# Second attention of a decoder kernel: the second batch's transposes in words of their own, its split and staged in two groups behind the second and the third unit's maxima

## The chip, the cores and the metric

The kernel runs as one program on one core of a Trainium2 chip. The metric is the device time of one execution in microseconds (us), lower is better; several runs are summed up by their median.

## What is computed

A decoder of two layers over x of 2 x 512 x 256 (two batches, b = 0 and 1), with layer normalisation behind each of its six parts. The change lies in the fourth part, the self-attention of the second layer, called the second attention here. Cut to it, the reference is:

```python
x = _layernorm(x + _L0_ffn_ref(x, ...))        # mixture of experts, ahead of it
# second attention: 16 heads of 16 dimensions, 512 keys, no projections
q = x * rotation_params; k = x * entangle_params; v = x      # per head and dimension
attn = softmax(einsum('bhid,bhjd->bhij', q, k) / 4)
x = _layernorm(x + einsum('bhij,bhjd->bhid', attn, v))
x = _layernorm(x + _L1_xattn_ref(x, ctx_1024, ...))          # third attention, behind it
x = _layernorm(x + _L1_ffn_ref(x, ...))
```

## The kernel before, in words

All five engines run instruction streams of their own, written out by hand; they meet at semaphores, and each does its work strictly in the written order. That order, not a planner, sets what comes when.

An attention (`attention`, one function for each engine) runs over 8 units of 4 heads (`quad` in the code), four units for each batch. For each unit TensorE computes the scores twice: as rows (`row_piece`, L539, queries on partitions; 16 matmuls of 512 columns, two of them fill one double bank `row_double`), from which VectorE takes the maxima (`maxima`, L1044, 8 reductions of one double each, then five small instructions L1051 to L1059 that turn the maxima and cut them into three bf16 parts), and transposed (`score_piece`, L551, keys on partitions), with the negated maxima as additional rows of the queries' stack. ScalarE makes exponentials of the transposed scores (L1462), and TensorE multiplies them with the values (`value_round`, L562). The maxima travel from VectorE through DRAM into the stack; SyncE issues these DMAs (`max_rows`, L1839 and L1842).

There are two double banks for row scores: a row score of double n waits until VectorE has reduced double n - 2 (`row_free`). TensorE runs its row scores ahead: the first unit's 16 and `LEAD` = 12 of the second unit's stand in front of the first transposed score; after that one transposed score, one row score of the next unit and at times a value round alternate. Doubles 14 and 15, the last two of the second unit, are so computed between the first four transposed scores. The first transposed score of a unit waits for that unit's maxima in the stack (`negm_in`).

Queries and keys enter as three bf16 parts each, for accuracy. In the second attention they come from the transposed rows `xT`: TensorE transposes x (`transpose_by_dim`), ScalarE copies it to `xT` (`half_by_dim`, L1391), VectorE makes the first two parts (`split`, L852, L854 and L861: a scaled bf16 copy, the rest, its bf16 copy), and GpSimd the third (`third`, L1676). A split of keys and one of queries for a batch b and a half c of the dimensions is one group; there are four groups, numbered 2b + c. SyncE copies each group's parts into the stacks of keys and queries, with 12 DMAs (`stacks_of_group`, `stage`, L1812); the first group of the first batch is staged by ScalarE and SyncE apart (L1544, L1994). The units 0 to 3 use groups 0 and 1, the units 4 and 5 group 2, the units 6 and 7 group 3.

The first batch's split stands ahead of the attention (`split_half(0)`). The second batch's (`split_half(1)`, 12 instructions of VectorE) is handed to VectorE's `attention` as `second_half` and stands between the first and the second unit's maxima. On GpSimd its thirds stand behind the copies of values of units 0 and 1 (`place`, L1628). On SyncE group 2 is staged between the first and the second unit's max rows, group 3 between the second's and the third's. The exponentials are kept in a ring of eight tiles (`weights`), four of which lie in `xT`; so ScalarE waits ahead of the fifth exponential until all groups' rests are made (`first_weights_free`, a count of `rest_ready`). On SyncE each later unit's output is stored (`store_out`, L1852 and L1855) after the max rows of the unit two further on, and VectorE inverts the sums of unit q after the maxima of unit q + 3 (`invert_spread`, L1065).

The third attention is the same loop with the same sizes (512 keys, 8 units); its splits all come ahead of it.

Of the kernel before, what the change touches and what calls it, by code (L numbers as in the profile page):

```python
# [28 lines left out]
B, T, D = 2, 512, 256  # L29
# [67 lines left out]
def decoder(nc, a, out):  # L97
    with ExitStack() as ctx:
# [75 lines left out]
        def kparts(i, keys):  # L174
            return pbf[:, 3 * DC * N + i * DC * keys:3 * DC * N + (i + 1) * DC * keys]
# [31 lines left out]
        ys = [pool4[:, 1024 + i * D:1024 + (i + 1) * D] for i in range(YS_RING)]  # L207
        yg = [upper[:, i * D:(i + 1) * D] for i in range(2 * TT)]
        positions = idx8[:, 0:2 * TT]
        late_rests = [upper[:, 6144 + i * T:6144 + (i + 1) * T] for i in range(4)]  # L210
        masked = [probs[0:2], probs[2:4]]

# [605 lines left out]
        def _(dve):  # L818
# [211 lines left out]
                    cols = slice(c * N + b * T, c * N + (b + 1) * T)  # L1030
                    split(bank()[:, :], [p[:, cols] for p in qparts], QK_SCALE, qparts_ready, of_bank=True)
            keys0(1)
            def attention(i, keys, ln, second_half=lambda: None):

                sm = att_sems[i]
                doubles = QH * TJ * keys // 1024
                columns = QH * TJ // doubles

                def maxima(quad):

                    for d in range(doubles):
                        n = quad * doubles + d
                        dve.wait_ge(sm["row_full"], n + 1)
                        dve.tensor_reduce(negmax[:, d * columns:(d + 1) * columns],  # L1044
                                          row_double[n % 2].rearrange("p (c n) -> p c n", c=columns), X_AXIS, ALU.max,
                                          negate=True).then_inc(sm["row_free"], 1)
                    dve.wait_ge(sm["row_free"], (quad + 1) * doubles)
                    if quad >= 2:
                        dve.wait_ge(sm[f"negm_stored{quad % 2}"], 16 * (quad // 2))
                    part = [negparts[quad % 2][:, k * NM:(k + 1) * NM] for k in range(3)]  # L1050
                    step(dve.transpose(negmax_t[:, :], negmax[:, :]))  # L1051
                    sync()
                    step(dve.tensor_copy(part[0], negmax_t[:, :]))
                    sync()
                    step(dve.tensor_tensor(negres[:, :], negmax_t[:, :], part[0], ALU.subtract))
                    sync()
                    step(dve.tensor_copy(part[1], negres[:, :]))
                    sync()
                    dve.tensor_tensor(part[2], negres[:, :], part[1], ALU.subtract).then_inc(sm["negm_ready"], 1)  # L1059

                def invert_spread(quad):

                    dve.wait_ge(sm[f"out_stored{quad % 2}"], 32 * (quad // 2 + 1))
                    sums = sums_spread[:, quad * (SPREAD // 2):(quad + 1) * (SPREAD // 2)]
                    dve.reciprocal(sums, sums).then_inc(sm["inverted"], 1)  # L1065

                def invert(first, n):

                    sums = head_sums[i][:, 3 * T + first:3 * T + first + n]
                    dve.reciprocal(sums, sums).then_inc(sm["inverted"], 1)  # L1070

                maxima(0)
                second_half()
                maxima(1)
                for quad in range(1, QUADS):
                    if quad + 1 < QUADS:
                        maxima(quad + 1)
                    if quad >= 2:
                        invert_spread(quad - 2)
                layernorm_start(add_bank)  # L1080
                half_normalised(ln, 0)
                for par in range(2):
                    dve.wait_ge(sm[f"out_stored{par}"], 32 * QUADS // 2)
                for q in range(4):
                    invert(q * P, P)
# [193 lines left out]
                                             xt_(t), ALU.mult, ALU.add).then_inc(combined, 1)  # L1279
                    dve.wait_ge(combined, n + 1)  # L1280

            def split_half(b):

                dve.wait_ge(act_free, mark["xT3", b])
                for c in range(DC):
                    cols = slice(c * N + b * T, c * N + (b + 1) * T)
                    split(xT[:, cols], [kparts(j, N)[:, cols] for j in range(3)], rotent[:, DC + c:DC + c + 1], kparts_ready,
                          late_rests)
                    split(xT[:, cols], [p[:, cols] for p in qparts], rot_scaled[:, c:c + 1], qparts_ready, late_rests)

            layernorm_start(combine)
            half_normalised(2, 0)
            row_stats(TJ, combine)
            split_half(0)
            for t in range(TJ + 1, TT):
                row_stats(t, combine)
            half_moments(1)
            half_normalised(2, 1)
            attention(1, T, 3, lambda: split_half(1))

            def take_queries(b):

# [76 lines left out]
        def _(act):  # L1379
# [146 lines left out]
            def half_by_dim(half):  # L1526

                roots(2, half)
                for t in range(half * TJ, (half + 1) * TJ):
                    transposed(xT[:, :], t)  # L1530

            def half_values(half):

# [13 lines left out]
            half_values(0)  # L1547
            half_by_dim(1)
            half_values(1)
            attention(1, T, 3, RESTS_BEFORE + 4 * DC)  # L1550

# [54 lines left out]
        def _(pool):  # L1608
# [8 lines left out]
                presets[0] += 1  # L1617
                pool.wait_ge(ones_ready, 2 * presets[0])

            def attention(i, keys, second_half=lambda: None):  # L1620

                sm, pieces = att_sems[i], keys // P
                each = QH * pieces * HD
# [22 lines left out]
                pool.wait_ge(values_ready, VALUE_TILES[i][0])  # L1646
                place(0)
                place(1)
                second_half()
                for quad in range(2, QUADS):  # L1650
                    if quad == QUADS // B:
                        pool.wait_ge(values_ready, VALUE_TILES[i][1])
                    place(quad)
                    if quad % 2 == 0 and quad >= 4:
                        normalise(quad // 2 - 2, 1)
                normalise(2, 1)
# [87 lines left out]
            half_by_dim(0)  # L1744
            preset()

            def thirds_of_half(b):

                for c in range(DC):
                    cols = slice(c * N + b * T, c * N + (b + 1) * T)  # L1750
                    third([kparts(j, N) for j in range(3)], cols, kparts_ready, late_rests)
                    third(qparts, cols, qparts_ready, late_rests)

            thirds_of_half(0)
            half_by_dim(1)
            attention(1, T, lambda: thirds_of_half(1))
            for b in range(B):
                for c in range(DC):
                    third(qparts, slice(c * N + b * T, c * N + (b + 1) * T), qparts_ready)
# [23 lines left out]
        def _(sp):  # L1783
# [41 lines left out]
                sp.dma_start(qstack[EXTRA:KROWS, b * H * T:(b + 1) * H * T],  # L1825
                             a["q_rows"][:, b * H * T:(b + 1) * H * T]).then_inc(rows_loaded[b], 16)

            def collect(i, half_free=lambda turn: None, late_stacks=lambda b: None):

                sm = att_sems[i]  # L1830
                half_rows = lambda quad: slice(quad % 2 * 64, quad % 2 * 64 + 64)
# [37 lines left out]
                    sp.dma_start(head_sums[i][half_rows(quad), group_cols(quad)],  # L1869
                                 scr.unsqueeze(1).to_broadcast([QH, HD, T])).then_inc(sm[f"inverse_in{quad // 2}"], 16)  # L1870

                max_rows(0)
                late_stacks(0)
                max_rows(1)
                late_stacks(1)
                for quad in range(1, QUADS):
                    if quad + 1 < QUADS:
                        max_rows(quad + 1)
                    if quad == 2 and i == 0:
                        for g in range(HALVES_OF_HEADS):  # L1880
                            sp.wait_ge(k_staged[g], 2 * STAGED)
                    if quad >= 2:
                        return_inverse(quad - 2)
                    store_out(quad - 1)
                    if quad >= 4:
                        half_free(quad - 4)
# [123 lines left out]
                sp.dma_start(ctxT1[:, at:at + S2],  # L2010
                             a["ctxT_dim"][c * P:(c + 1) * P, b * S2:(b + 1) * S2]).then_inc(ctx_in, 16)

            collect(1, context_part, lambda b: stacks_of_group(DC + b))
            for i, name in ((0, "Wq"), (3, "Wc")):
                sp.dma_start(sbk(slot(i)), chunked(a[f"x1_{name}"])).then_inc(wmat_in, 16)
            for g in range(HALVES_OF_HEADS):
# [90 lines left out]
```

## Time and profile before

| | |
|---|---|
| three runs, us | 1030.43, 1032.23, 1032.44; median 1032.23 |
| the profiled execution, us | 1031.82, of which the span from first to last instruction 1030.0 |
| mean granted TensorE clock | 0.909 of full speed |
| busy share of the span | PE 86%, DVE 67%, ACT 42%, POOL 16% |

PE is TensorE's matmuls, DVE VectorE, ACT ScalarE, POOL GpSimd, SPq the DMA queue of SyncE. Times in rows count from the start of the span. A granted clock of 1.00 is the upper of TensorE's two levels (2.4 GHz), 0.50 the lower (1.2 GHz). The second attention runs from about 608 to 736 us, the third from about 802 us.

### The profile page before, as it was taken

The page shows a single profiled execution, that of the slowest core. Times are in us where ns is not written, and L with a number is a line of the kernel's source. Part 1 is how long each engine was busy: PE and PEld are TensorE (multiplying, and loading weights), DVE is VectorE, ACT ScalarE, POOL GpSimd, SP SyncE. Part 2 cuts the span into 40 slices and gives each one's busy share as a digit, 9 for nine tenths or more (in the row PEclk, how much of TensorE's full clock was granted, in tenths as well). Part 3 has the DMA queues.
Part 4 walks back from the last instruction along what each step waited for, and adds up shares of the span by engine and source line. Part 5 has one row for each costly group of instructions (what it writes and reads, how often), then busy time and mean ns, then how long its engine had stood idle before and what let it go on. Part 6 is the DMA issues. An engine that isn't in the chain of part 4 may idle for free. (4 is left out here: it accounts for less than half of the span.)

```text
span 1030.0 us, 12035 instructions
## 1 busy us (share of the span) xinstructions
PE 887.3 (86%) x4054; PEld 403.7 (39%) x4054; DVE 694.7 (67%) x1142; ACT 433.2 (42%) x833; POOL 161.6 (16%) x194
## 2 busy tenths in 40 slices
PE   6988988899999988998999935999786799976896
PEld 2565653122222225555666611222232122234563
DVE  4667877788888626315661389887377788747965
ACT  0200321388888981222222321777522177752222
POOL 2200122000000000662111141000114000011211
PEclk9986998599999998999999955999898599988998
DMA  8780077300003249212111352212322000110001
GB/s 280 195 270 7 13 162 155 60 2 7 14 14 115 75 160 349 85 24 67 47 42 36 106 123 63 70 26 68 98 71 58 9 10 26 26 38 1 1 0 41
DMA packets 76885, 77.56 MB, mean 75 GB/s; under 512 B 26806, under 2 KB 62216, under 8 KB 76424
## 3 DMA queue, kind: packets, MB, share of 16 engines
q1 hardware_dynamic: 73324, 70.78, 24.5%
q0 software_dynamic: 2640, 5.26, 1.6%
q10 hardware_dynamic: 864, 0.79, 0.3%
q8 instruction: 33, 0.54, 0.2%
q14 instruction: 24, 0.20, 0.1%
HBM read 40.11 MB, written 10.19 MB: 49 GB/s over the span
## 5 line engine op out<-in xcount | busy, mean ns | idle before, releaser
L1044 DVE TENSOR_REDUCE negmax<-row_banks 128x1 f32<-128x1024 f32 (+1 forms) x256 | 300.9, 1215 | 64.3 <-PE row_banks L539 64.2
L539 PE MATMUL row_banks<-arena 100*128 100x512 bf16 (+1 forms) x512 | 210.2, 432 | 49.7 <-DVE negmax L1044 28.8
L551 PE MATMUL act_bank<-arena 99*128 99x512 bf16 x512 | 193.1, 391 | 7.0 <-DMA arena<-max_scr 3.6
L539 PEld LDWEIGHTS row_banks<-arena 100*128 100x128 bf16 (+1 forms) x512 | 48.0, 101 | 220.3 <-DVE negmax L1044 156.6
L325 PE MATMUL row_banks<-arena,parts 128*128 (+1 forms) x324 | 92.3, 425 | 0.5 <-ACT parts L1415 0.5
L1462 ACT ACTIVATE pool<-act_bank 128x512 f32<-128x512 f32 x128 | 70.8, 598 | 51.5 <-PE act_bank L551 51.3
L1462 ACT ACTIVATE pool<-act_bank,maskbias 128x512 f32<-128x512 f32 x128 | 81.3, 688 | 17.1 <-PE act_bank L551 17.0
L1462 ACT ACTIVATE xT<-act_bank,maskbias 128x512 f32<-128x512 f32 x128 | 80.7, 690 | 10.4 <-PE act_bank L551 9.8
L551 PEld LDWEIGHTS act_bank<-arena 99*128 99x128 bf16 x512 | 49.1, 99 | 83.3 <-ACT pool L1462 25.7
L1462 ACT ACTIVATE xT<-act_bank 128x512 f32<-128x512 f32 x128 | 70.2, 606 | 17.6 <-PE act_bank L551 17.5
L562 PE MATMUL out_bank<-xT,arena 128*32 128x512 f32 x512 | 68.2, 605 | 2.2 <-ACT xT L1462 2.2
L562 PE MATMUL out_bank<-pool,arena 128*32 128x512 f32 x512 | 69.5, 615 | 0.3
L325 PEld LDWEIGHTS row_banks<-arena,parts 128*128 128x128 f32 x324 | 54.5, 191 | 16.3 <-issue 12.0
L325 PE MATMUL row_banks<-xT,wmat 128*128 128x512 f32 x96 | 47.5, 654 | 11.8 <-DMA wmat<-in_ret_qk 8.9
L1248 DVE TENSOR_TENSOR pool<-row_banks,pool 128x512 f32<-128x512 f32 x23 | 15.9, 691 | 59.5 <-PE row_banks L325 59.5
L1628 POOL COPY arena<-arena 128x256 f32<-128x256 f32 (+1 forms) x24 | 11.7, 494 | 250.4 <-PE out_bank L562 245.6
L325 PE MATMUL act_bank<-arena,parts 128*128 x92 | 43.4, 594 | 1.1 <-ACT parts L1489 1.1
L900 DVE TENSOR_TENSOR x<-row_banks,x 128x256 f32<-128x256 f32 x48 | 19.9, 414 | 35.6 <-PE row_banks L325 25.2
L1494 ACT ACTIVATE pool<-act_bank 128x512 f32<-128x512 f32 x23 | 13.7, 597 | 69.0 <-PE act_bank L325 69.0
L1676 POOL TENSOR_TENSOR parts<-pool,parts 128x512 bf16<-128x512 f32 (+1 forms) x22 | 25.5, 1161 | 102.3 <-DVE parts L861 102.3
L1422 ACT COPY arena<-act_bank 128x256 f32<-128x256 f32 x16 | 6.0, 372 | 79.0 <-PE act_bank L325 79.0
L1734 POOL DMA_INDIRECT y_scr<-pool,targets x23 | 23.1, 1006 | 98.3 <-DVE pool L1253 90.0
(217 smaller groups left out, 1205.2 us busy)
## 6 DMA issues: line engine op xcount, KB each, us to landing
arena<-parts SPq DMA_DIRECT2D x138, 128.0 KB, 2.4
arena<-in_w SPq DMA_DIRECT2D x26, 512.0 KB, 6.4
arena<-parts SPq DMA_DIRECT2D x24, 256.0 KB, 7.6
arena<-wmat SPq DMA_DIRECT2D x28, 128.0 KB
xs_scr<-in_zeros SPq DMA_DIRECT2D x1, 2944.0 KB, 12.7
parts<-xs_scr SPq DMA_DIRECT2D x23, 128.0 KB, 2.0
arena<-in_table SPq DMA_DIRECT2D x4, 512.0 KB, 7.8
arena<-in_ctxT SPq DMA_DIRECT2D x1, 2048.0 KB, 13.3
```

The costliest lines, as they stand in the source:

```text
L325: last = pe.matmul(dst, l, r, start=(i == 0), stop=(i == len(pairs) - 1))
L539: last = pe.matmul(row_double[double % 2][:, half * 512:(half + 1) * 512], qstack[0:row_rows, u * T + t * P:u * T + (t + 1) * P], kstack[0 ...
L551: pe.matmul(act_bank[n % NS][:, :], kstack[0:KROWS - 1, keys_at(u, k * P, P)], qstack[0:KROWS - 1, u * T:(u + 1) * T], start=True, stop=Tr ...
L562: last = pe.matmul(out_bank[h * VW:(h + 1) * VW, :], quad_values[quad % 2][:, at:at + VW], weights[(quad * steps + k * QH + h) % 8], start ...
L900: emptied(dve.tensor_tensor(xt_(t), bank()[:, 0:D], xt_(t), ALU.add))
L1044: dve.tensor_reduce(negmax[:, d * columns:(d + 1) * columns], row_double[n % 2].rearrange("p (c n) -> p c n", c=columns), X_AXIS, ALU.max, ...
L1248: emptied(dve.tensor_tensor(hs[j % 2], bank()[:, :], hs[j % 2], ALU.mult))
L1462: act.activation(weights[n % 8], act_bank[n % NS][:, :], ACT.Exp, bias=maskbias[:, at:at + 1] if i == 0 else 0.0).then_inc(sm["probs_ready ...
L1494: emptied(act.activation(hs[j % 2], bank()[:, :], ACT.Silu))
L1628: pool.tensor_copy(quad_values[quad % 2].rearrange("p (x two) -> p x two", two=2)[:, 0:each, 0], values[:, quad * each:(quad + 1) * each]) ...
L1676: pool.tensor_tensor(p[2][0:n, cols], ring[thirds[0] % len(ring)][0:n, :], p[1][0:n, cols], ALU.subtract).then_inc(ready, 1)
L1734: pool.indirect_dma_start(y_scr[:, :], bass.IndirectOffsetOnAxis(ap=targets[:, j:j + 1], axis=0), ys[j % YS_RING], None).then_inc(ys_store ...
```

## The change

The copies of the second batch's transposed rows go to `second_xT`, 1024 words a partition in `upper` that hold gathered expert outputs until then, instead of `xT`. ScalarE's wait ahead of the fifth exponential now counts the first batch's four splits only. The functions handed to `attention` (VectorE, GpSimd) and `collect` (SyncE) are called behind every unit and do one group each: group 2 behind the second unit's maxima (VectorE), its first two value copies (GpSimd) and its max rows (SyncE), group 3 behind those of the third unit. The other calls of `attention` and `collect` hand in nothing.

```diff
+        second_xT = upper[:, 0:DC * T]
@@ VectorE
-            def attention(i, keys, ln, second_half=lambda: None):
+            def attention(i, keys, ln, behind=lambda quad: None):
...
-                maxima(0)
-                second_half()
-                maxima(1)
+                for quad in range(2):
+                    maxima(quad)
+                    behind(quad)
                 for quad in range(1, QUADS):
                     if quad + 1 < QUADS:
                         maxima(quad + 1)
+                        behind(quad + 1)
                     if quad >= 2:
                         invert_spread(quad - 2)
...
-            def split_half(b):
+            def split_group(b, c):
                 dve.wait_ge(act_free, mark["xT3", b])
-                for c in range(DC):
-                    cols = slice(c * N + b * T, c * N + (b + 1) * T)
-                    split(xT[:, cols], ...)
-                    split(xT[:, cols], ...)
+                cols = slice(c * N + b * T, c * N + (b + 1) * T)
+                src = second_xT[:, c * T:(c + 1) * T] if b else xT[:, cols]
+                split(src, ...)
+                split(src, ...)
...
-            split_half(0)
+            split_group(0, 0)
+            split_group(0, 1)
...
-            attention(1, T, 3, lambda: split_half(1))
+            attention(1, T, 3, lambda quad: split_group(1, quad - 1) if quad in (1, 2) else None)
@@ ScalarE
-                    transposed(xT[:, :], t)
+                    transposed(second_xT if half else xT[:, :], t % TJ)
...
-            attention(1, T, 3, RESTS_BEFORE + 4 * DC)
+            attention(1, T, 3, RESTS_BEFORE + 2 * DC)
@@ GpSimd
                 place(0)
                 place(1)
-                second_half()
+                behind(1)
                 for quad in range(2, QUADS):
...
                     place(quad)
+                    behind(quad)
...
-            attention(1, T, lambda: thirds_of_half(1))
+            attention(1, T, lambda quad: thirds_of_group(1, quad - 1) if quad in (1, 2) else None)
@@ SyncE
-                max_rows(0)
-                late_stacks(0)
-                max_rows(1)
-                late_stacks(1)
+                for quad in range(2):
+                    max_rows(quad)
+                    late_stacks(quad)
                 for quad in range(1, QUADS):
                     if quad + 1 < QUADS:
                         max_rows(quad + 1)
+                        late_stacks(quad + 1)
...
-            collect(1, context_part, lambda b: stacks_of_group(DC + b))
+            collect(1, context_part, lambda quad: stacks_of_group(DC + quad - 1) if quad in (1, 2) else None)
```

## Rows read from the trace of the kernel before

**Rows 1.** The page's slices: granted TensorE clock in 40 slices, in tenths.
```profile
PEclk9986998599999998999999955999898599988998
```

**Rows 2.** Waits of TensorE, 600 to 720 us: us in total, times, longest us.
```profile
PE row_banks L539 <- DVE negmax L1044: 14.2, 10, 10.1
```

**Rows 3.** Timeline of VectorE, entry of the second attention: start us, us, instruction.
```profile
625.70 0.48 DVE L852 TENSOR_SCALAR parts<-xT,rotent 128x512 bf16<-128x512 f32 x1
626.21 0.75 DVE L854 SCALAR_TENSOR_TENSOR arena<-xT,rotent,parts 128x512 f32<-128x512 f32 x1
...
627.85 1.52 DVE L854 SCALAR_TENSOR_TENSOR arena<-xT,rot_scaled,parts 128x512 f32<-128x512 f32 x1
...
629.75 0.48 DVE L852 TENSOR_SCALAR parts<-xT,rotent 128x512 bf16<-128x512 f32 x1
...
634.58 7.05 DVE L1044 TENSOR_REDUCE negmax<-row_banks 128x2 f32<-128x1024 f32 x6
```

**Rows 4.** Timeline of TensorE, second attention; in brackets the idle time before.
```profile
635.85 2.17 PE L539 MATMUL row_banks<-arena 96*128 96x512 bf16 x4 [10.11 <-DVE negmax L1044]
...
640.16 0.63 PE L551 MATMUL act_bank<-arena 99*128 99x512 bf16 x1
...
647.37 0.39 PE L539 MATMUL row_banks<-arena 96*128 96x512 bf16 x1
...
659.44 0.39 PE L539 MATMUL row_banks<-arena 96*128 96x512 bf16 x1 [0.52 <-DVE negmax L1044]
...
671.63 0.39 PE L539 MATMUL row_banks<-arena 96*128 96x512 bf16 x1 [0.62 <-DVE negmax L1044]
```

**Rows 5.** Timeline of TensorE, entry of the third attention.
```profile
819.17 0.63 PE L551 MATMUL act_bank<-arena 99*128 99x512 bf16 x1
...
827.25 0.38 PE L539 MATMUL row_banks<-arena 96*128 96x512 bf16 x1
...
839.31 0.39 PE L539 MATMUL row_banks<-arena 96*128 96x512 bf16 x1 [0.51 <-DVE negmax L1044]
```

**Rows 6.** Timeline of VectorE, entry of the third attention.
```profile
813.58 7.06 DVE L1044 TENSOR_REDUCE negmax<-row_banks 128x2 f32<-128x1024 f32 x6
...
822.90 1.22 DVE L1044 TENSOR_REDUCE negmax<-row_banks 128x2 f32<-128x1024 f32 x1 [0.56 <-PE row_banks L539]
...
825.17 1.22 DVE L1044 TENSOR_REDUCE negmax<-row_banks 128x2 f32<-128x1024 f32 x1
...
838.03 3.48 DVE L1044 TENSOR_REDUCE negmax<-row_banks 128x2 f32<-128x1024 f32 x3
```

**Rows 7.** Windows: stretch, us, busy PE, PEld, DVE, ACT, POOL, granted clock, DMA, GB/s.
```profile
592.00:594.00 2.00, 0.00 (x0) 0.00 (x0) 1.27 (x6) 0.79 (x4) 0.49 (x1) 0.94 0.05 8
...
466.00:469.00 3.00, 0.03 (x1) 0.00 (x0) 2.56 (x5) 0.00 (x0) 0.97 (x1) 1.00 0.75 63
469.00:472.00 3.00, 2.70 (x12) 2.21 (x13) 0.47 (x2) 0.37 (x1) 1.94 (x2) 1.00 0.62 203
...
640.00:644.50 4.50, 4.50 (x12) 1.47 (x11) 3.54 (x4) 2.64 (x5) 0.00 (x0) 0.50 0.00 0
645.50:650.00 4.50, 4.50 (x28) 1.18 (x28) 4.05 (x7) 2.77 (x7) 0.00 (x0) 1.00 0.07 13
...
819.20:825.50 6.30, 6.30 (x18) 1.69 (x20) 5.09 (x10) 5.01 (x8) 0.00 (x0) 0.50 0.01 3
...
167.00:170.00 3.00, 1.50 (x6) 0.34 (x6) 3.00 (x4) 0.00 (x0) 0.00 (x0) 1.00 0.56 87
170.50:173.50 3.00, 2.19 (x5) 0.39 (x6) 3.00 (x4) 0.00 (x0) 0.00 (x0) 0.50 0.85 96
```

**Rows 8.** Timeline of SyncE's DMA queue: start us, us, line, DMAs issued.
```profile
627.32 1.88 SPq L1842 DMA_DIRECT2D arena<-max_scr  x3
629.24 7.70 SPq L1812 DMA_DIRECT2D arena<-parts  x12
```

**Rows 9.** Timeline of GpSimd, the first third of the second batch.
```profile
627.50 1.32 POOL L1676 TENSOR_TENSOR parts<-arena,parts 128x512 bf16<-128x512 f32 x1 [11.51 <-DVE parts L861]
```

More of the change, by code:

```diff
@@ L1280, in combine @@
                     dve.wait_ge(combined, n + 1)
-            def split_half(b):
+            def split_group(b, c):
                 dve.wait_ge(act_free, mark["xT3", b])
-                for c in range(DC):
-                    cols = slice(c * N + b * T, c * N + (b + 1) * T)
-                    split(xT[:, cols], [kparts(j, N)[:, cols] for j in range(3)], rotent[:, DC + c:DC + c + 1], kparts_ready,
-                          late_rests)
-                    split(xT[:, cols], [p[:, cols] for p in qparts], rot_scaled[:, c:c + 1], qparts_ready, late_rests)
+                cols = slice(c * N + b * T, c * N + (b + 1) * T)
+                src = second_xT[:, c * T:(c + 1) * T] if b else xT[:, cols]
+                split(src, [kparts(j, N)[:, cols] for j in range(3)], rotent[:, DC + c:DC + c + 1], kparts_ready,
+                      late_rests)
+                split(src, [p[:, cols] for p in qparts], rot_scaled[:, c:c + 1], qparts_ready, late_rests)
             layernorm_start(combine)
@@ L1618, in preset, with attention @@
                 pool.wait_ge(ones_ready, 2 * presets[0])
-            def attention(i, keys, second_half=lambda: None):
+            def attention(i, keys, behind=lambda quad: None):
                 sm, pieces = att_sems[i], keys // P
@@ L1745, in _, with thirds_of_group @@
             preset()
[L1747 to L1754, printed above, removed]
+            def thirds_of_group(b, c):
+                cols = slice(c * N + b * T, c * N + (b + 1) * T)
+                third([kparts(j, N) for j in range(3)], cols, kparts_ready, late_rests)
+                third(qparts, cols, qparts_ready, late_rests)
+            thirds_of_group(0, 0)
+            thirds_of_group(0, 1)
             half_by_dim(1)
-            attention(1, T, lambda: thirds_of_half(1))
+            attention(1, T, lambda quad: thirds_of_group(1, quad - 1) if quad in (1, 2) else None)
             for b in range(B):
@@ L1826, in query_rows, with collect @@
                              a["q_rows"][:, b * H * T:(b + 1) * H * T]).then_inc(rows_loaded[b], 16)
-            def collect(i, half_free=lambda turn: None, late_stacks=lambda b: None):
+            def collect(i, half_free=lambda turn: None, late_stacks=lambda quad: None):
                 sm = att_sems[i]
```

## The prediction

> **What bounds the kernel now.** One core runs one long dependent program, so I look for the stretch that the change touches and ask which wait ends last there. The first view is the page's line of granted clocks in 40 slices of 25.75 us [rows 1]: two neighbouring slices, about 592 to 644 us, stand at 5, that is at the lower of TensorE's two levels (1.2 of 2.4 GHz). That is the entry of the second attention, the edited code. The second view, who waited for whom on TensorE between 600 and 720 us [rows 2], gives one large item: the row-score matmuls (L539) waited 14.2 us for the maxima of VectorE (L1044), 10.1 us of it in one piece. The third is the order in time of both engines there [rows 3, 4]. VectorE ends the first unit's maxima, then runs the twelve instructions of the second batch's split from 625.70 to 634.58 (8.88 us), and only then reduces the second unit's rows. TensorE has two double banks for row scores, so a double can be computed only when the one two before it is reduced; it stands for 10.11 us until 635.85 and issues its first transposed score at 640.16.
>
> The fourth view is the third attention of the same kernel, which runs the same loop with the same sizes and no split in it [rows 5, 6]. It shows what is left when the split is taken out, and I use it as the ruler. From 646 us on TensorE never waits longer than about 0.6 us for VectorE: the unit after the one at 659.44 reaches the same point at 671.63, 12.19 us later [rows 4]. Whatever is won or lost by 659.44 is therefore carried to the end.
>
> **The change, part by part.** *Own words for the transposes.* The second batch's transposed rows go to other SBUF words, of the same size, so the four copies of ScalarE cost what they cost. ScalarE's exponentials, which overwrite the old place from the fifth piece on, then need wait only for the first batch's splits. Before, the splits were over long before the first exponential, so by itself this is worth nothing; it allows the rest.
>
> *The first unit's maxima are followed by the second unit's at once.* VectorE turns to the second unit at 625.70 [rows 3]. In the third attention it turns at 813.58 and the first transposed score starts at 819.17, 5.59 us later [rows 5, 6]. This includes the round of the maxima through DRAM, whose three last issues take until 629.20 [rows 8] and which runs on the same queue in both attentions. So the first score comes at 625.70 + 5.59 = 631.29 and not at 640.16: 8.87 us earlier.
>
> *The first group goes behind the second unit's maxima.* In the third attention the last of these reductions starts at 822.90, and the next unit's first one at 825.17, 6.00 us after the first score [rows 5, 6]; here that is 637.29. Now six split instructions stand in between. Their price is 4.05 us, the first group of before (625.70 to 629.75); the second group took 629.75 to 634.58 = 4.83 us [rows 3]. The two differ in one instruction: the first subtraction takes 0.75 us, the ones after it 1.52 us, with GpSimd's 1.32 us subtraction running beside them [rows 3, 9]. A group that stands alone starts with GpSimd quiet, as the first group did, so I take 4.05 and keep 4.83 for the range. VectorE is then at 641.34, reduces one double (1.22 us [rows 6]) and frees TensorE at 642.56. Without the split TensorE would be at this row score, the ninth of the unit, 8.08 us after the first score (827.25 less 819.17 [rows 5]): at 639.37. It waits 3.2 us, and up to about 1.6 us more if the clock has risen early and it arrives sooner; the release at 642.56 stays where it is.
>
> *The second group goes behind the third unit's maxima.* From that row score the third attention's VectorE needs 10.78 us (827.25 to 838.03 [rows 5, 6]) until the unit's maxima are written: 642.56 + 10.78 = 653.34, plus 4.05 is 657.39, plus a third of 3.48 us for one reduction is 658.55. TensorE would come to its ninth row score 12.06 us after the last one, less the 0.51 us that it waits there [rows 5]: at 654.11. It waits 4.4 us and resumes at about 658.6, where before it resumed at 659.44 [rows 4].
>
> So at one clock the sum is 658.6 - 659.44 = **-0.8 us**; with 4.83 us for each group it is -0.8 + 2 x 0.78 = +0.7 us. The 8.87 us won at the entry come back as two waits, 3.2 us and 3.9 us longer than without splits, and as 0.87 us by which the ruler is slower over its first nine pieces than before was (8.08 against 640.16 to 647.37 = 7.21 us [rows 4, 5]). VectorE's work is only moved; what stays hidden behind it are the two doubles that TensorE can run ahead.
>
> *The clock.* In place of one idle stretch at a time when the clock was low anyway, there are two, of 3 to 5 us and of 4.4 us, in the middle of a run at full clock. After such gaps I expect the lower level. Of the same row-score matmuls at full clock with gaps between them, busy half of 167 to 170 us, the clock is 0.50 from 170.5 on; an idle stretch that begins at 592 us lowers it before 594 (mean 0.94). Against it stands one gap: 466 to 469 us, with almost no matmul, and 1.00 again in 469 to 472 [rows 7]. The Trainium skill ("TensorE: Matmul & The Clock Gate", section "Why this matters for your kernels") advises against idle gaps between bursts of matmuls in mid-kernel, because the clock then falls back. By that rule both waits lower the clock and the sum is the +4.0 below; by the gap at 466 us neither does and it stays at -0.8.
>
> What a fall costs comes from rows at both levels. After TensorE goes over to unbroken work at 640.16 the clock is still 0.50 up to 644.5 and 1.00 from 645.5 on [rows 4, 7]: some 4.8 us. In the third attention it is low beyond 825.5, over 6.3 us after 819.17 [rows 5, 7], and the nine pieces then take 0.87 us more: roughly half of the extra low time is lost, as half the clock should. So a fall costs about 4.8 / 2 = 2.4 us, between 1.5 us (an estimate: 3 us of low clock, where the fall comes late) and 3.4 us. Two falls: -0.8 + 4.8 = **+4.0 us**.
>
> *The queues.* SyncE issues the third stack's twelve DMAs (7.70 us [rows 8]) behind the second unit's max round instead of in front of it, and the fourth stack's behind the third unit's. GpSimd's thirds for the last group stand behind one more copy, which waits for the first unit's output, done by about 650, before they are wanted. The later stack issues end near 665 (657 + 7.7), and the store of the first unit's output stands behind them. VectorE asks for it after the fourth unit's maxima, at 670 to 674. I cost the queues at nothing; without that cover VectorE, and TensorE with it, would wait 1 to 3 us.
>
> **The sum.** The profiled execution took 1031.82 us (span 1030.0, 1.8 around it), 0.4 us under the median 1032.23 of the runs shown. 1031.82 - 0.8 + 4.8 = 1035.8 us.
>
> **Rivals.** (1) Neither wait lowers the clock: 1031.0. This is the case on the other side: it decides at the two waits, from the point where a gap of 3 to 4.5 us is passed at full clock. The gap at 466 us speaks for it, the stretch at 167 us against it, and that one has the same matmuls. Chance 0.12. (2) Only one wait does, the second more likely, since the first can come soon after a rise and be as short as 3.2 us: -0.8 + 2.4, 1033.4. Chance 0.20. (3) The splits are hidden wholly, since VectorE idles some 0.5 us at several doubles of each unit: then only the ruler counts, 8.87 - 0.87 = 8 us less, 1023.8. Against it: TensorE is released by the reduction that stands behind the split in program order, and has two doubles of lead, not four. Chance 0.04. (4) The queue of SyncE becomes late: the output store lands behind the fourth stack and VectorE waits for it; 1 to 3 us on top of the forecast, about 1037.8. For it: twelve issues stand in front. Against it: 2 us of slack at the least by the sum above. Chance 0.06. (5) The change doesn't do what it says, since the first score waits for something else (the max round or the first stack): then the entry stays near 640, the two waits come on top and the time is about 8 us longer. The third attention's 5.59 us speak against it. Chance 0.01.
>
> **How the numbers follow.** The forecast has the chance 0.57. About 0.2%, or 2.1 us, is what a measurement of this kernel can tell from no change. Faster by more than that: rival 3 and a little of rival 1, 0.06. Within it: rivals 1 and 2 and the low end of the forecast (two short falls, about +2), 0.32. Slower: the rest, 0.62. The range for 8 in 10 goes from rival 1, 1030.8, to the forecast with two long falls or with a late queue, 1037.8.
>
> **What would show each step.** First transposed score 5.6 us after VectorE's turn to the second unit, near 631.3; a wait of TensorE for VectorE of 3 to 5 us at the ninth row score of the first unit, near 642.6, and of 4.4 us in the second unit, near 658.6 or 2 to 3 us later; each split group at 4.05 us; a granted clock of 0.50 for some us behind each wait; from there units of 12.2 us as before. A clock that stays at 1.00 through both waits makes the forecast wrong by 4.8 us; waits much shorter than these would mean that VectorE's split is hidden after all.

## The result, and the profile after

| | kernel before | changed kernel |
|---|---|---|
| first comparison, median of 5 runs, us | 1032.44 (1030.43 to 1033.49) | 1038.33 (1034.56 to 1040.95) |
| its ratio, 95% interval | | 1.0054 [1.0028, 1.0080] |
| second comparison, 35 and 12 runs | 1033.17 (1030.09 to 1039.83) | 1038.04 (1034.88 to 1040.63) |
| its ratio, 95% interval | | 1.0041 [1.0023, 1.0059] |
| profiled execution, us | 1031.82 | 1038.48 (span 1036.7) |

The change makes the kernel slower, by 0.5% in the first comparison and 0.4% in the second; 0.39% was forecast (1035.8 on 1031.82). The first median, 1038.33, lies 0.5 us above the range.

The timeline of VectorE at the entry of the second attention, changed kernel (start us, us, instruction; every line number is a few higher than before). It answers to [rows 3].

```profile
627.46 7.05 DVE L1045 TENSOR_REDUCE negmax<-row_banks 128x2 f32<-128x1024 f32 x6
...
638.97 0.48 DVE L853 TENSOR_SCALAR parts<-arena,rotent 128x512 bf16<-128x512 f32 x1
639.49 0.75 DVE L855 SCALAR_TENSOR_TENSOR arena<-arena,rotent,parts 128x512 f32<-128x512 f32 x1
...
641.13 1.52 DVE L855 SCALAR_TENSOR_TENSOR arena<-arena,rot_scaled,parts 128x512 f32<-128x512 f32 x1
...
643.03 3.55 DVE L1045 TENSOR_REDUCE negmax<-row_banks 128x2 f32<-128x1024 f32 x3
...
656.68 0.48 DVE L853 TENSOR_SCALAR parts<-arena,rotent 128x512 bf16<-128x512 f32 x1
...
660.74 2.35 DVE L1045 TENSOR_REDUCE negmax<-row_banks 128x2 f32<-128x1024 f32 x2
```

The whole stage begins 1.76 us later than before (627.46 for 625.70), which happened ahead of the changed code. Each group stands alone and takes 4.06 us (638.97 to 643.03, 656.68 to 660.74), with the short first subtraction of 0.75 us. The timeline of TensorE there, where brackets hold the idle time before, answers to [rows 4].

```profile
633.04 0.63 PE L552 MATMUL act_bank<-arena 99*128 99x512 bf16 x1
...
644.30 0.39 PE L540 MATMUL row_banks<-arena 96*128 96x512 bf16 x1 [3.88 <-DVE negmax L1045]
...
662.01 0.61 PE L540 MATMUL row_banks<-arena 96*128 96x512 bf16 x1 [4.58 <-DVE negmax L1045]
675.73 0.39 PE L540 MATMUL row_banks<-arena 96*128 96x512 bf16 x1 [0.62 <-DVE negmax L1045]
```

Where one gap of 10.11 us stood, there are two waits, of 3.88 and 4.58 us, both for VectorE's reductions. The windows of the changed kernel (columns as in [rows 7]) show the clock around them:

```profile
638.00:640.50 2.50, 2.43 (x14) 0.47 (x12) 2.29 (x8) 1.56 (x3) 0.00 (x0) 1.00 0.05 10
640.50:644.20 3.70, 0.00 (x0) 0.00 (x0) 3.63 (x6) 0.62 (x2) 2.33 (x2) 1.00 0.17 35
645.00:648.00 3.00, 3.00 (x12) 0.39 (x11) 1.58 (x2) 1.14 (x2) 0.00 (x0) 0.50 0.72 190
648.50:657.00 8.50, 8.50 (x49) 2.58 (x48) 7.12 (x11) 6.70 (x13) 0.42 (x1) 1.00 0.29 78
658.00:661.50 3.50, 0.00 (x0) 0.00 (x0) 3.43 (x5) 0.13 (x1) 1.92 (x2) 1.00 0.05 6
662.00:665.00 3.00, 2.98 (x12) 0.63 (x12) 2.31 (x2) 1.19 (x2) 0.06 (x1) 0.50 0.72 193
665.50:675.00 9.50, 9.50 (x56) 2.89 (x52) 7.46 (x12) 7.00 (x14) 0.42 (x1) 1.00 0.34 95
```

TensorE goes into both waits at 1.00 and works at 0.50 after them, for some 3.4 us each time: 12 matmuls in 3.0 us at 645 and at 662, 49 in 8.5 us between. From the end of the first unit's maxima the third unit's ninth row score comes after 675.73 - 627.46 = 48.27 us, before after 671.63 - 625.70 = 45.93 us: the changed stage costs **2.34 us** in this profile. The span is 6.7 us longer. Of the rest, 1.76 us were lost ahead of the stage and 2.6 us behind it, in code that the change doesn't touch; the runs below say how far these belong to it.

SyncE's queue, changed kernel, answers to [rows 8]: the two stores of the first unit's output and sums (L1856, L1859) stand behind the fourth stack and are issued at 667.96 and 668.60.

```profile
642.44 7.96 SPq L1816 DMA_DIRECT2D arena<-parts  x12
...
660.18 7.73 SPq L1816 DMA_DIRECT2D arena<-parts  x12
667.96 0.60 SPq L1856 DMA_DIRECT2D arena<-wmat  x1
668.60 0.60 SPq L1859 DMA_DIRECT2D gnsum<-wmat  x1
```

VectorE's inversion, which needs both, starts 5.75 us after the second is issued, right behind the small instructions of the fourth unit's maxima, so the late stores delay nobody here:

```profile
674.35 0.24 DVE L1066 RECIPROCAL gnsum<-gnsum 128x16 f32<-128x16 f32 x1
```

### The profile page after: what moved, and what is told of

It is laid out like the page before. It is cut to its first block and busy times, and to the rows that moved or that the text cites. A ratio compares the mean times of both kernels' runs of the same rounds, so it can differ in the third digit from the quotient of the medians.

```text
span 1036.7 us, 12037 instructions
## 1 busy us (share of the span) xinstructions
PE 893.2 (86%) x4054; PEld 404.8 (39%) x4054; DVE 693.4 (67%) x1142; ACT 433.4 (42%) x833; POOL 161.4 (16%) x194
```

## The experiments

Twelve runs, each with one profile. **Stage** is counted on VectorE from the end of the first unit's maxima to the first inversion of sums: 44.55 us before, 46.89 us in the changed kernel. Being inside one execution, it doesn't see what happens elsewhere. Ratios are against the kernel before on the same chip.

| run | stage, us | against before | ratio of times, 95% interval |
|---|---|---|---|
| changed kernel, first profile | 46.89 | +2.34 | 1.0054 [1.0028, 1.0080] |
| again | 48.44 | +3.89 | 1.0041 [1.0023, 1.0059] |
| words | 44.55 | 0.00 | 1.0015 [0.9998, 1.0032] |
| ctrl | 44.56 | +0.01 | 0.9994 [0.9984, 1.0004] |
| fill | 43.79 | -0.76 | 1.0027 [1.0014, 1.0041] |
| fill2 | 43.78 | -0.77 | 1.0003 [0.9993, 1.0013] |
| one | 45.83 | +1.28 | 1.0018 [1.0001, 1.0034] |
| both | 46.72 | +2.17 | 1.0032 [1.0020, 1.0044] |
| none | 38.98 | -5.57 | 0.9960 [0.9947, 0.9974] |
| keep | 43.22 | -1.33 | 1.0001 [0.9992, 1.0010] |
| quarters | 43.82, next unit 13.39 | +0.48 with that unit | 1.0024 [1.0011, 1.0038] |
| long | one later unit and a bit: +5.27 | +5.27 | 1.0056 [1.0037, 1.0074] |
| short | the same: +1.84 | +1.84 | 1.0029 [1.0015, 1.0043] |

**What belongs to the change at all: again, words, ctrl.** *Again* is the changed kernel, unaltered.

> The changed kernel once more, unaltered. The stage is counted on VectorE from the end of the first unit's maxima to the first inversion of sums: 44.55 us before (625.70 to 670.25), 46.89 us after (627.46 to 674.35). Theory F (the two new waits of TensorE each lower its clock, and nothing else belongs to the change): the stage is again 46.9 us with a granted clock of 0.50 behind both waits; the 1.75 us lost ahead of the stage and the 2.6 us lost behind it are falls of the clock elsewhere and differ in a new profile, by up to 2 us each. Rival L (the change costs something elsewhere too, by its new words or its order): 1.75 us ahead and 2.6 us behind the stage come again, within 0.3 us, and the time stays 5.9 us above the kernel before.

Both waits and both falls came again, but the stage was 48.44 us: the second fall lasted longer. The timeline of TensorE and a window of this run:

```profile
661.94 0.61 PE L540 MATMUL row_banks<-arena 96*128 96x512 bf16 x1 [4.57 <-DVE negmax L1045]
677.20 0.39 PE L540 MATMUL row_banks<-arena 96*128 96x512 bf16 x1 [0.62 <-DVE negmax L1045]
```

```profile
662.00:668.00 6.00, 6.00 (x18) 1.45 (x19) 3.12 (x3) 2.19 (x4) 0.00 (x0) 0.50 0.75 201
```

The unit behind the second wait takes 15.26 us, where the first profile has 675.73 - 662.01 = 13.72 us and an undisturbed unit 12.19 us: a fall there cost 3.07 us and 1.53 us. The expectation of 46.9 us had no room for that; the price of one fall differs twofold from run to run. Of the losses outside the stage, the one ahead of it came again (1.68 us), where up to 2 us of difference were expected; the one behind it was 0.92 us and not 2.6. *Words* keeps the new words and the shorter wait, in the old order:

```diff
-                for quad in range(2):
-                    maxima(quad)
-                    behind(quad)
+                maxima(0)
+                behind(1)
+                behind(2)
+                maxima(1)
```

> The new words and the shorter wait of the exponentials alone; both groups stand again behind the first unit's maxima on VectorE, and GpSimd and SyncE have their old order. Theory F: the stage is that of before, 44.5 us, and the time within 1.5 us of the kernel before. Rival L: the words cost something: 2 us or more above the kernel before, or a lower clock ahead of the stage.

Its stage is that of before to the hundredth; its time lies 0.15% above, with an interval that touches 1. *Ctrl* is the kernel before against itself.

> The kernel before, unaltered, timed against itself, as the measure of what a comparison of these medians can tell. Every theory: the stage (end of the first unit's maxima to the first inversion on VectorE) is 44.5 us, and the time within 0.15% of the kernel before. If it lies as far above it as the new words alone did (1.5 us), that 1.5 us is no cost of the words.

It came out at 0.9994, so the comparison doesn't by itself lift a kernel by 0.15%; the words' 0.15% stays undecided (fill2, below, contains the words too and is at 1.0003). What ctrl does settle, with the others, is the 1.76 us ahead of the stage. A window of it, and TensorE's gap at 466 us in the first profile of before, in words, in the changed kernel's first profile and in ctrl:

```profile
470.00:473.00 3.00, 2.92 (x8) 2.47 (x9) 0.00 (x0) 0.37 (x1) 1.77 (x2) 0.50 0.67 221
```

```profile
469.30 0.44 PE L340 MATMUL act_bank<-cst,parts 128*128 128x128 f32 x2 [3.27 <-DMA parts<-xs_scr]
```

```profile
470.83 0.44 PE L341 MATMUL act_bank<-cst,parts 128*128 128x128 f32 x2 [3.35 <-DMA parts<-xs_scr]
```

```profile
469.36 0.44 PE L341 MATMUL act_bank<-cst,parts 128*128 128x128 f32 x2 [3.44 <-DMA parts<-xs_scr]
```

```profile
470.08 0.69 PE L340 MATMUL act_bank<-cst,parts 128*128 128x128 f32 x2 [5.08 <-DMA parts<-xs_scr]
```

This is the gap at 466 us, a wait for a DMA, behind which the clock had stayed at 1.00 in [rows 7]. In 12 of the 14 profiles taken, this one of the unchanged kernel among them, the clock is lowered there; only the first profile of before and that of words passed it, and theirs are the two shortest gaps, 3.27 and 3.35 us against 3.44 to 5.08. From the end of the gap to the start of the stage the first profile of before takes 625.70 - 469.30 = 156.40 us and words 156.41; the changed kernel takes 627.46 - 469.36 = 158.10 us in its first profile and as much in again, ctrl 157.89. The fall there costs 1.5 to 1.7 us, and that is the loss ahead of the stage. The execution that I had summed from was a lucky one in this place, and the loss is none of the change.

Of the 2.6 us behind the stage most lies at 764 us, between the second and the third attention. A window of the changed kernel's first profile, then of ctrl:

```profile
764.30:767.60 3.30, 3.30 (x5) 1.32 (x4) 2.50 (x4) 0.00 (x0) 2.19 (x2) 0.50 0.22 56
```

```profile
764.30:767.60 3.30, 3.30 (x9) 1.46 (x8) 2.70 (x5) 0.00 (x0) 1.16 (x1) 1.00 0.50 131
```

TensorE's stretch around it takes 773.13 - 761.55 = 11.58 us in the changed kernel, 11.41 in again, and 767.84 - 757.96 = 9.88 us before: 1.5 to 1.7 us. Eight of the 14 profiles have this fall: both of the changed kernel, but also keep, long and short, which have neither the new words nor the new order; before, ctrl and words lack it, and so does fill, which has both. So neither words nor order is needed for it. That the change, by its later times, makes it more frequent isn't excluded by one profile a run.

**Clock or wait: fill and fill2.** The changed kernel, with TensorE given something to do in the waits:

```diff
-                    pe.matmul(act_bank[n % NS][:, :], ...).then_inc(sm["score_full"], 1)
+                    for _ in range({(1, 0, 8): 16, (1, 1, 8): 20}.get((i, quad, m), 1)):
+                        last = pe.matmul(act_bank[n % NS][:, :], ...)
+                    last.then_inc(sm["score_full"], 1)
```

> The changed kernel, with the ninth transposed score of the first unit issued 16 times and that of the second unit 20 times into its own bank, so that TensorE works through most of the two waits (3.7 and 4.6 us in the changed kernel) instead of standing; the result is the same. Theory F: the granted clock stays at 1.00 through both waits, the stage loses 3.4 us of low clock at each place, that is some 3.3 us in all: 43.6 us, 0.9 us below before, and the time is 3.3 us below the changed kernel. Rival (the waits cost by their length, not by the clock): the stage stays at 46.9 us or grows.

The stage is 43.79 us, against 43.6 expected and 46.9 without the filling. The clock stands at 1.00 through both places:

```profile
637.50:644.00 6.50, 5.88 (x31) 2.15 (x30) 6.22 (x13) 2.14 (x4) 2.48 (x2) 1.00 0.05 8
656.00:662.00 6.00, 5.52 (x30) 1.86 (x29) 5.92 (x7) 1.68 (x3) 2.48 (x2) 1.00 0.37 94
```

The time, however, stayed at 1.0027. The profiled execution was the fastest of the twelve (1032.16 us, median 1035.97), so its stage need not be that of the others. Fill2 has 12 and 15 repeats.

> The filled kernel with fewer repeats (12 and 15 in place of 16 and 20), so that TensorE can't be held up by its own filling where its clock is still low when the first wait begins. Theory F: stage 43.8 us as with the fuller filling if the clock stays at 1.00, and the time at or just below the kernel before. Rival (the fuller filling was itself what cost some of the time): it lies 1 us or more below the first filled kernel's ratio of 1.0027.

It has the same stage, 43.78 us, still at 1.00 although waits of 2.05 and 1.55 us are left, and its time is level with the kernel before:

```profile
644.75 0.39 PE L540 MATMUL row_banks<-arena 96*128 96x512 bf16 x1 [2.05 <-DVE negmax L1047]
660.88 0.39 PE L540 MATMUL row_banks<-arena 96*128 96x512 bf16 x1 [1.55 <-DVE negmax L1047]
```

```profile
637.50:644.00 6.50, 5.20 (x27) 1.74 (x25) 6.19 (x13) 2.77 (x5) 1.69 (x2) 1.00 0.05 8
656.00:662.00 6.00, 4.45 (x24) 1.75 (x26) 5.86 (x9) 1.57 (x3) 2.48 (x2) 1.00 0.26 63
```

The same order with the same work of VectorE, without the falls, costs nothing that the interval shows (0.9993 to 1.0013), and what the falls cost is the whole difference of the stages, 46.89 - 43.78 = 3.11 us: the change's loss in its stage is the clock. That the fuller filling held TensorE up in other executions than the profiled one was not seen in a trace; only its time speaks for it, and fill's 1.0027 stays unexplained.

**The price of one wait: long and short.** The kernel before, with n copies on VectorE behind the sixth unit's maxima:

```diff
+                        if i == 1 and quad + 1 == 5:
+                            dve.wait_ge(qparts_ready, 12)
+                            for _ in range(8):            # 4 in short
+                                step(dve.tensor_scalar(late_rests[1], late_rests[0], 1.0, None, ALU.mult))
+                                sync()
```

> The kernel before with a wait by itself: eight VectorE copies of 128x512 on spare words, some 3.6 to 4.1 us, behind the sixth unit's maxima in the second attention, in the middle of the steady run; nothing else is touched. It prices one wait of the changed kernel's size alone. Theory F: TensorE waits these 3.6 to 4.1 us more in that unit, its clock falls there, and the unit takes 12.18 + 3.8 + 1.7 to 3.4 us = 17.7 to 19.4 us; the other units stay at 12.18. Rival (a wait costs its length and no more): 15.8 to 16.3 us with the clock at 1.00.

> The same with four copies, some 1.9 us. It shows whether a wait of half the size also lowers the clock. Theory F has no number for where this begins: either the unit takes 12.18 + 1.9 = 14.1 us with the clock at 1.00, or 15.8 us and more with a fall. Rival (length and no more): 14.1 us.

TensorE's row score and the windows behind it, of long and then of short:

```profile
703.15 0.61 PE L539 MATMUL row_banks<-arena 96*128 96x512 bf16 x1 [4.31 <-DVE negmax L1044]
716.92 0.39 PE L539 MATMUL row_banks<-arena 96*128 96x512 bf16 x1 [0.62 <-DVE negmax L1044]
```

```profile
703.20:706.40 3.20, 3.20 (x12) 0.58 (x12) 2.25 (x2) 1.19 (x2) 0.00 (x0) 0.50 0.22 70
```

```profile
702.13 0.39 PE L539 MATMUL row_banks<-arena 96*128 96x512 bf16 x1 [2.46 <-DVE negmax L1044]
714.31 0.39 PE L539 MATMUL row_banks<-arena 96*128 96x512 bf16 x1 [0.62 <-DVE negmax L1044]
```

```profile
702.20:705.50 3.30, 3.30 (x19) 1.07 (x20) 2.66 (x3) 1.84 (x4) 0.00 (x0) 1.00 0.08 10
```

The long wait is 4.31 - 0.62 = 3.69 us longer than usual, and the unit behind it 13.77 - 12.18 = 1.59 us: 5.28 us in all, of which 1.6 us are the clock. The short one adds 1.84 us and passes at 1.00; the unit behind it takes 12.18 us. One wait of the changed kernel's size, alone in the steady run, does what both do there. Long fell a little short of the 5.5 to 7.2 us that I expected, again because the fall was cheaper.

**Other placements: one, both, quarters, none.** *One* puts group 2 back behind the first unit's maxima (the calls `quad - 1 if quad in (1, 2)` of VectorE and SyncE become `quad // 2 if quad in (0, 2)`).

> Group 2 back behind the first unit's maxima (split, thirds and stack copies), group 3 behind the third unit's as in the changed kernel: one wait instead of two. Theory F: the first score comes 4.05 us later than in the changed kernel, the wait in the first unit is gone, the one in the second unit stays at 4.4 us and lowers the clock once: at one clock -8.87 + 4.05 + 0.87 + 3.99 = 0.0 us against before, with one fall of 1.7 us the stage is 46.2 us. Rival (waits without the clock): 44.6 us.

Stage 45.83 us for 46.2: the wait in the first unit is gone (0.34 us), the one in the second is 4.57 us, and one fall follows, which makes the unit behind it 675.43 - 661.19 = 14.24 us long, 2.05 us more than undisturbed. At one clock that leaves -0.8 us, as in the changed kernel, where 0.0 was expected. *Both* puts the two groups behind the second unit's maxima.

> Both groups behind the second unit's maxima (split, thirds and stack copies), none behind the third's: one wait of TensorE of 8 to 9.7 us in place of two. Theory F: at one clock the sum is -8.87 + 0.87 + 3.18 + 4.83 = 0.0 us against before; one fall of the clock, which costs 1.7 to 3.4 us: stage 46.2 to 48.0 us, and 1.7 to 3.4 us above before in time. Rival (the waits cost by number, some 2 us each, whatever the clock): 44.5 us plus 1.2 us.

```profile
650.21 0.61 PE L540 MATMUL row_banks<-arena 96*128 96x512 bf16 x1 [9.31 <-DVE negmax L1045]
664.45 0.39 PE L540 MATMUL row_banks<-arena 96*128 96x512 bf16 x1 [0.52 <-DVE negmax L1045]
```

One wait of 9.31 us, one fall, 46.72 us, in the expected range; two waits with 8.5 us of waiting cost about as much (2.34 us) as one with 9.3 us (2.17 us). *Quarters* cuts the groups into keys and queries, four pieces behind the first four units' maxima (`split_group(1, quad // 2, quad % 2 == 0, quad % 2 == 1) if quad < 4`, the same for GpSimd and SyncE).

> The changed kernel with the second batch's split in four pieces (keys and queries of each group by themselves, with their thirds and stack copies), one behind the maxima of each of the first four units. At one clock, against before: -8.87 + 0.87 + 1.66 for the first piece, which delays the entry, + 1.5 + 1.6 + 2.3 for three short waits of TensorE = -0.9 us. Theory F, if waits of about 2 us pass at full clock: stage 43.7 us, the time some 0.9 us below before. If these short waits lower the clock too, 1.7 us and more for each. Rival (each wait has a cost of its own, whatever the clock): 46 us or more.

My expectation forgot that the fourth piece lies behind the mark. With the unit in which it falls, the sum is 43.82 + 13.39 = 57.21 us against 44.55 + 12.18 = 56.73 us: +0.48 us, where -0.9 us was expected at one clock. The timeline tells why:

```profile
645.97 0.39 PE L540 MATMUL row_banks<-arena 96*128 96x512 bf16 x1 [1.12 <-DVE negmax L1045]
...
659.69 0.46 PE L540 MATMUL row_banks<-arena 96*128 96x512 bf16 x1 [2.16 <-DVE negmax L1045]
...
675.09 0.39 PE L540 MATMUL row_banks<-arena 96*128 96x512 bf16 x1 [2.27 <-DVE negmax L1045]
...
688.49 0.39 PE L540 MATMUL row_banks<-arena 96*128 96x512 bf16 x1 [1.84 <-DVE negmax L1045]
```

```profile
660.00:663.20 3.20, 3.20 (x12) 0.44 (x10) 1.99 (x2) 1.19 (x2) 0.00 (x0) 0.50 0.43 106
```

Of three waits of about 2 us, one lowered the clock, the others did not. The unit behind the wait of 2.16 us takes 675.09 - 659.69 = 15.40 us, 1.57 us more than an undisturbed unit and the longer wait in it (12.18 + 2.27 - 0.62 us). Without this fall the sum is -1.1 us. *None* leaves the split out (8 of 512 columns, stacks filled from the first batch's parts).

> The changed kernel with the second batch's split cut to 8 of 512 columns (VectorE and GpSimd), and its stacks filled from the first batch's parts instead, so that the second batch's result is that of other queries and keys: the splits' work is left out, all else stands. It measures the ruler. Theory F: neither wait is left (the six small instructions of a group take some 1.2 us), the first score comes 5.6 us after the turn and the stage is 8.87 - 0.87 = 8.0 us shorter than before, less 1 to 2 us for what the small splits still cost: 36.6 to 38.5 us, with a clock that rises once and stays. Rival (the splits were hidden already): the stage is that of the changed kernel less the falls, about 43.6 us.

38.98 us, half a microsecond above the expected 36.6 to 38.5. VectorE's line at the mark tells why:

```profile
668.35 0.25 DVE L1066 RECIPROCAL gnsum<-gnsum 128x16 f32<-128x16 f32 x1 [0.82 <-DMA gnsum<-wmat]
```

The inversion waits 0.82 us for the store behind the fourth stack: the late queue of rival 4 comes true here, where the stage is some 5 us shorter than fill's. Otherwise it would start at 667.44, as soon after the small instructions as in the other profiles, and the stage be 38.07 us. The splits were not hidden: the six small instructions of a group take 1.2 us in place of 4.06, so the two groups are 5.7 us shorter, and the stage at one clock is 43.78 - 38.07 = 5.7 us shorter. Another 3.1 us against the changed kernel are the falls that did not come.

**The clock at the entry: keep.** The kernel before with matmuls of constants where TensorE stands or waits in the entries of both attentions:

```diff
+                extra = {}
+                if i == 1:
+                    extra = {20: 30, 22: 3, 24: 3, 26: 3}
+                if i == 2:
+                    extra = {0: 22, **{r: 3 for r in range(8, 28, 2)}}
...
+                    for _ in range(extra.get(r, 0)):
+                        pe.matmul(act_bank[NS - 1][:, :], constants[:, 0:P], constants[:, 0:T], start=True, stop=True)
                     row_piece(r)
```

> The kernel before, with matmuls of constants into an unused bank put where TensorE stands anyway: 30 in the 10.1 us gap of the second attention, 22 ahead of the third attention's first row score, and three per double of row scores up to the first transposed score in both; the result is the same. Theory F (the level of the clock at the entry is worth the time that the order is not): the clock is at 1.00 when the first transposed score comes, the second attention's stage is 2.4 to 2.8 us shorter than before (41.8 to 42.2 us), the third attention's about 3.3 us, and the time 5 us below the kernel before and 9 below the changed one. Rival (the clock at the entry doesn't matter, because VectorE sets the pace): the stage stays at 44.5 us or grows by what the additional matmuls take.

The clock was up (1.00 from 632.5 us), the stage only 1.33 us shorter, and the time unchanged. The expectation missed, and this line of VectorE shows how:

```profile
638.52 9.13 DVE L1053 TENSOR_REDUCE negmax<-row_banks 128x2 f32<-128x1024 f32 x8
```

All eight reductions of the second unit run without a gap: with TensorE at full clock, VectorE sets the pace of the entry. In the third attention the 22 matmuls held up the first row score by about 1.5 us (27.68 us from the last argmax to the turn, 26.2 us before), which gave back most of what the clock won there.

## Why the prediction was wrong, point by point

**The order of events came out as worked.** From the end of the first unit's maxima the first score came after 5.58 us (5.59 forecast), the release of the first wait after 644.30 - 627.46 = 16.84 us (642.56 - 625.70 = 16.86). The groups took 4.06 us each (4.05). From the first release to the second it took 17.71 us, against 660.88 - 644.75 = 16.13 us at one clock (fill2) and 15.99 forecast; less the fall in the first wait the second release stood where it was worked out. At one clock the sum was to be -0.8 us; fill and fill2, where the clock stays up, measured -0.76 and -0.77. Two waits of 3.2 to 4.8 and of 4.4 us were forecast, 3.88 and 4.58 measured. The queues of SyncE and GpSimd cost nothing here, as argued; in none the store came late by 0.82 us.

**The step that was mis-sized is the price of a fall.** I took 2.4 us from 4.8 us of low clock at the entry, with 1.5 and 3.4 us as bounds. Measured: 17.71 - 16.13 = 1.58 us and 13.72 - 12.19 = 1.53 us in the first profile, 1.59 us in long, 2.05 us in one, 3.07 us for the second fall in again. The stage so cost +2.34 and +3.89 us, not +4.0. The entry was also the wrong row to take a price from: keep shows that there VectorE hides part of the low clock. Both ends of the bounds were nearly met.

**The step that failed is the base and what was left out of the range.** The working said that what is won or lost by 659.44 is carried to the end, and added it to one profiled execution, 1031.82 us, 0.6 us under the median 1032.44 of the comparison. But the clock also rises and falls elsewhere, differently in each execution: that profile had passed the gap at 466 us, which 12 of 14 profiles don't, and [rows 7] was read as evidence that such a gap can well be passed. In the first profile after, 1.76 us ahead of the stage and 2.6 us behind it came on top, 4.4 us that the sum put at nothing, against 1.7 us by which the stage was cheaper than forecast (+2.34 for +4.0). The loss ahead is the fall at 466 us, which ctrl has in the unchanged kernel; of the loss behind, 1.7 us are the fall at 764 us, whose tie to the change stays open. That the second comparison's +0.41% lies so near the forecast +0.39% is therefore luck in part: the terms are not those of the sum. The 35 runs of the kernel before spread over 9.7 us. A range of -5.0 to +2.0 us around the forecast, made from the terms of the stage alone, had no term for that, and the first median of five fell 0.5 us outside.

**The rivals.** Neither wait lowers the clock (0.12): fell, both did in both profiles; the gap of 3.27 us that spoke for it was shorter than either wait. Only one does (0.20): fell for the changed kernel; *one* shows what it gives. Hidden splits (0.04): fell, by none and both. A late queue (0.06): fell for the changed kernel, where 5.75 us lie between the issue and the inversion, and appeared in none, where they are 2.28 us. An entry that doesn't move (0.01): fell, by the first score.

**What stays open.** Most kernels came out higher in time than their stage says: the changed kernel +3.2 us in the first comparison and +0.3 us in the second, fill +3.6, quarters +2.0, words +1.5, keep and none +1.4, both +1.1 us, but ctrl -0.6 us. Falls such as those at 466 and 764 us move a profile by 1.5 to 1.7 us each, and one profile a run can't tell whether a part of the difference follows from the shifted timing. By time, the order costs 1038.04 - 1034.67 = 3.4 us (again less words, same chip), between the +2.34 and the +3.89 us of the two stages.

## What to carry to other kernels

Moving work off an entry where an engine stands anyway, into a steady run where it has to wait again, is worth the difference of what lies beside it (here 0.8 us of 8.9), and the waits in the steady run have a second price where they lower TensorE's clock: here 1.5 to 3.1 us each, more than the gain. Sum such a change inside the stage, from the same mark in both profiles, and price it with the waits filled by repeated matmuls as well as empty: that one edit separates the clock from the order. Before adding a stage's sum to one profiled time, look at what the clock did in that execution in places that the change doesn't touch.

## What was unexpected in the hardware

The length of a wait alone doesn't say whether the clock falls. Waits of 2.46 us (short), 2.27 and 1.84 us (quarters) passed at 1.00, one of 2.16 us in quarters did not, and nor did any of 3.88 us or more; the gap at 466 us passed in 2 of 14 executions, at 3.27 and 3.35 us, and lowered the clock in the twelve others, at 3.44 us and more. The rule against idle gaps between bursts of matmuls that I had weighed from the Trainium skill ("TensorE: Matmul & The Clock Gate", section "Why this matters for your kernels", row "Avoid throughput drops mid-kernel") held for the two waits of this change in both profiles. And additional matmuls, here repeats of one that was due anyway, held the clock at 1.00 through waits that lower it otherwise, and made the stage 3.1 us shorter (46.89 to 43.78 us).
